# Edge counts of a graph network: the running sums move from VectorE to GpSimd, a stage later

### What does this kernel compute?

```python
msgs = transformed[edge_types, src]
agg = jnp.zeros((N_REL, num_nodes, D_OUT), x.dtype).at[edge_types, dst].add(msgs)
q, k, v = jnp.split(jnp.transpose(agg, (1, 0, 2)) @ in_proj_w.T + in_proj_b, 3, axis=-1)
scores = jnp.einsum('nrhd,nshd->nhrs', q, k) / np.sqrt(hd)   # then softmax, mix of v, projections
```

### What does the change do?

- `Blocks`: the running sum on VectorE goes. ScalarE copies each block's counts out of PSUM as bf16 (`copy`) and stores them as they are in a new tensor `visit_blocks`; there are four copy buffers, and three sets of one-hots in place of two.
- `RunningBlocks`, new, lives in the relation stage: SP fetches each block's counts (162.5 KB), GpSimd adds them to the running sum over *all* blocks (f32, no restart at a new piece), and SP stores each sum (325 KB) in `blocks`. Three buffers each way.
- SP's bring-backs and row stores in that stage move to ScalarE's queue. To make room in SBUF, one group of windows fewer is kept (`KEPT` 17 to 16): 53 windows are spilled in place of 47, and there are nine bring-backs in place of eight.
- The dense sums load f32 sums, and VectorE takes the difference of one block's last sum and the last sum of the block before it, in place of the cast.
- The register loads are packed: TensorE loads one word for a group and takes three numbers out of it, at the group's start; VectorE loads one word in place of two. TensorE does the group's second count between the two window products. Setup makes the words (seven small operations for five).

```diff
+    def copy(self, act, k):
+        s = k % self.COPIES
+        if k >= self.COPIES:
+            act.wait_ge(self.stored[s], 16 * (k // self.COPIES))
+        act.wait_ge(self.counted, k + 1)
+        act.activation(self.copies[:, s, :].rearrange("p (two n) -> p two n", two=2), self.ps[:, k % 2, :, 0:BHALF],
+                       ACT.Copy).then_inc(self.copied, 1)
...
+class RunningBlocks:
+    BROUGHT, SUMS = 3, 3
...
+    def sync(self, sp):
+        for k in range(BV + self.BROUGHT):
+            if k >= self.BROUGHT:
+                sp.wait_ge(self.summed, k - self.BROUGHT + 1)
+            if k < BV:
+                sp.dma_start(self.brought[:, k % self.BROUGHT, :], self.env.visit_blocks[k]).then_inc(self.landed[k % self.BROUGHT], 16)
+            if k >= self.BROUGHT:
+                done = k - self.BROUGHT
+                sp.dma_start(self.env.blocks[done], self.sums[:, done % self.SUMS, :]).then_inc(self.stored[done % self.SUMS], 16)
...
+    def gpsimd(self, pool):
+        pool.memset(self.sums[:, self.SUMS - 1, :], 0.0).then_inc(self.emptied, 1)
+        pool.wait_ge(self.emptied, 1)
+        for k in range(BV):
+            pool.wait_ge(self.landed[k % self.BROUGHT], 16 * (k // self.BROUGHT + 1))
+            if k >= self.SUMS:
+                pool.wait_ge(self.stored[k % self.SUMS], 16 * (k // self.SUMS))
+            if k > 0:
+                pool.wait_ge(self.summed, k)
+            pool.tensor_tensor(self.sums[:, k % self.SUMS, :], self.sums[:, (k - 1) % self.SUMS, :], self.brought[:, k % self.BROUGHT, :],
+                               ALU.add).then_inc(self.summed, 1)
...
                 for g in range(groups):
                     for k in blocks_of(g):
-                        blocks.add_up(v, k)
                         if k + blocks.HOT < BV:
                             blocks.one_hots(v, k + blocks.HOT)
...
             def _(pe):
                 for g in range(groups):
-                    for k in blocks_of(g):
+                    word = pe.value_load(over.slot_words[0:1, g:g + 1], min_val=256, max_val=256 * QUADS * over.per_quad + 255)
...
+                    mine = list(blocks_of(g))
+                    for k in mine[:1]:
                         blocks.count(pe, k)
-                    upto = pe.value_load(over.upto[0:1, end:end + 1], min_val=1, max_val=QUADS * over.per_quad)
-                    first = [pe.value_load(over.slot[0:1, g * step + i:g * step + i + 1], min_val=0, max_val=SLOTS * CHUNKS - chunks)
-                             for i in range(step)]
...
                         mm.then_inc(multiplied, 1)
+                        if i == 0:
+                            for k in mine[1:]:
+                                blocks.count(pe, k)
...
-                        v.tensor_copy(weights[:, t % floats, :, i * BW:(i + 1) * BW],
-                                      raw[:, w % raws, 0:BH * BW].rearrange("p (h d) -> p h d", h=BH)).then_inc(converted, 1)
+                            ins = v.tensor_tensor(block_of, upto(w), upto(w - 1), ALU.subtract)
...
-KEPT = 17
+KEPT = 16
...
+                    if g + 2 < NS - KEPT:
+                        bring_back(g + 2)
                     exps(g)
...
                     copy_weights(g)
+                    if g > 0:
+                        store_rows(g - 1)
```

More of the change, by code:

```diff
@@ L2511 @@
 class Blocks:
-    HOT, SUMS = 2, 3
+    HOT, COPIES = 3, 4
     def __init__(self, env, st, ph):
@@ L2520, in __init__ @@
         self.low = sb(env, st, "block_low", [128, BV, BCHUNKS])
-        self.same = sb(env, st, "block_same", [128, BV])
         self.low_hot = sb(env, st, "low_hot", [128, self.HOT, BCHUNKS, 128], BF16)
         self.cell_hot = sb(env, st, "cell_hot", [128, self.HOT, BCHUNKS, BX], BF16)
-        self.sums = sb(env, st, "block_sums", [128, self.SUMS, BX], U16)
+        self.copies = sb(env, st, "block_copies", [128, self.COPIES, BX], BF16)
         self.ps = ps(env, st, "block_ps", [128, 2, 2, 512])
-        self.landed, self.hot, self.counted, self.summed = [ph.sem() for _ in range(4)]
-        self.stored = [ph.sem() for _ in range(self.SUMS)]
+        self.landed, self.hot, self.counted, self.copied = [ph.sem() for _ in range(4)]
+        self.stored = [ph.sem() for _ in range(self.COPIES)]
     def sync(self, sp):
         env = self.env
-        for tile, kept in ((self.wide, env.block_wide), (self.key, env.block_key), (self.low, env.block_low), (self.same, env.block_same)):
+        for tile, kept in ((self.wide, env.block_wide), (self.key, env.block_key), (self.low, env.block_low)):
             sp.dma_start(tile[:], kept).then_inc(self.landed, 16)
@@ L2567, in store @@
     def store(self, act, k):
-        s = k % self.SUMS
-        act.wait_ge(self.summed, k + 1)
-        act.dma_start(self.env.blocks[k], self.sums[:, s, :]).then_inc(self.stored[s], 16)
+        s = k % self.COPIES
+        act.wait_ge(self.copied, k + 1)
+        act.dma_start(self.env.visit_blocks[k], self.copies[:, s, :]).then_inc(self.stored[s], 16)
     def all_stored(self, act, beyond):
-        for s in range(self.SUMS):
-            act.wait_ge(self.stored[s], 16 * len(range(s, beyond, self.SUMS)))
+        for s in range(self.COPIES):
+            act.wait_ge(self.stored[s], 16 * len(range(s, beyond, self.COPIES)))
@@ L2616, in _ @@
                 for k in range(BV):
-                    blocks.store(act, k)
+                    blocks.copy(act, k)
+                    if k > 0:
+                        blocks.store(act, k - 1)
+                blocks.store(act, BV - 1)
                 blocks.all_stored(act, BV)
@@ L2640, in _ @@
                 v.memset(sums[0:rows, 0:half, :], 0.0).then_inc(cleared, 1)
-                v.memset(blocks.sums[:], 0).then_inc(cleared, 1)
-                v.wait_ge(cleared, 3)
+                v.wait_ge(cleared, 2)
                 for k in range(blocks.HOT):
@@ L3073, in _ @@
                     copy_weights(g)
+                    if g > 0:
+                        store_rows(g - 1)
+                store_rows(NS - 1)
+                for b in range(2):
+                    act.wait_ge(stored[b], 16 * len(range(b, NS, 2)))
             @block.vector
```

105 lines of the change are left out of this document (58 added, 47 removed).

### Where does the old version spend its time?

The page is one execution under the profiler, slowest core; times in us unless marked ns, Lnnn a source line. Parts: engine busy times, 40 slices in busy tenths (PEclk is TensorE's granted clock), DMA queues, the critical chain, the costliest instruction groups (busy, mean ns, idle before and its releaser), DMA issues. The chain is left out here.

```text
span 5253.2 us, 69672 instructions
## 1 busy us (share of the span) xinstructions
PE 4205.7 (80%) x21605; PEld 3233.8 (62%) x21605; DVE 2940.1 (56%) x6142; ACT 1114.1 (21%) x2401; POOL 1407.1 (27%) x1307
## 2 busy tenths in 40 slices
PE   5899975654734777777999975999599999989978
PEld 2566543433533454444899965888488767768855
DVE  4588888887337999997455555000433322233354
ACT  1243330001221000000333322444100333320023
POOL 0477755545343454442000010211300000000011
PEclk9899988996877989999999986999799999999989
DMA  2699966530663444444000012999332100013200
GB/s 72 193 290 286 286 219 182 163 102 25 193 176 117 126 125 127 126 127 145 30 29 7 7 59 94 335 323 322 105 107 69 51 1 0 1 37 104 68 14 25
DMA packets 427613, 639.42 MB, mean 122 GB/s; under 512 B 69887, under 2 KB 346372, under 8 KB 427148
## 3 DMA queue, kind: packets, MB, share of 16 engines
q1 hardware_dynamic: 318538, 392.46, 23.4%
q0 software_dynamic: 62656, 189.33, 12.7%
q10 hardware_dynamic: 46080, 53.27, 2.8%
HBM read 472.35 MB, written 162.56 MB: 121 GB/s over the span
## 5 line engine op out<-in xcount | busy, mean ns | idle before, releaser
L2747 PE MATMUL sum_ps<-table_rows,block_weights 128*125 128x256 f32 x2500 | 564.7, 386 | 37.4 <-DMA table_rows<-k_table 37.4
L2672 PE MATMUL sum_ps<-gathered_rows,hit 128*126 x1376 | 401.3, 443 | 198.5 <-DVE window_sums L2636 159.3
L2747 PEld LDWEIGHTS sum_ps<-table_rows,block_weights 128*125 128x125 f32 x2500 | 464.6, 189 | 137.5 <-issue 70.5
L2502 POOL DMA_INDIRECT gathered_rows<-k_table,src_of_chunk x392 | 405.6, 1035 | 458.3 <-PE sum_ps L2672 327.8
L108 POOL DMA_INDIRECT rows_all<-kv_table,src_of_visit x416 | 440.8, 1060 | 224.7 <-issue 113.3
L2672 PEld LDWEIGHTS sum_ps<-gathered_rows,hit 128*126 128x126 f32 x1376 | 279.8, 213 | 294.6 <-issue 252.3
L2729 DVE CAST block_weights<-raw 128x625 f32<-128x625 uint16 x250 | 183.1, 797 | 373.4 <-PE sum_ps L2747 325.1
L2038 DVE TENSOR_TENSOR y<-out_ps,b 128x256 f32<-128x256 f32 x120 | 50.9, 425 | 553.2 <-PE out_ps L1937 553.2
L2552 PE MATMUL block_ps<-cell_hot,low_hot 128*128 128x325 bf16 x1280 | 241.6, 322 | 146.1 <-DVE cell_hot L2542 144.8
L1101 PE MATMUL ps_sum<-summand,hit 128*125 128x261 f32 x832 | 213.2, 399 | 146.2 <-DVE odd_sums L1061 124.9
L821 PE MATMUL ps_q<-q,hit_t 125*128 x832 | 293.1, 435 | 18.3 <-issue 16.4
(11 more groups left out here) (493 smaller groups left out, 7630.5 us busy)
## 6 DMA issues: line engine op xcount, KB each, us to landing
w<-in_L_ffn_W SPq DMA_DIRECT2D x112, 1024.0 KB
v_kept<-rows_all SPq DMA_DIRECT2D x104, 512.0 KB, 5.1
v_rows<-v_kept SPq DMA_DIRECT2D x104, 512.0 KB, 3.6
blocks<-block_sums ACTq DMA_DIRECT2D x320, 162.5 KB
raw<-blocks SPq DMA_DIRECT2D x250, 162.5 KB, 2.2
w<-in_L_ffn_w SPq DMA_DIRECT2D x64, 256.0 KB, 3.6
b<-in_L_ffn_b SPq DMA_DIRECT2D x88, 128.0 KB, 4.3
y_slots<-y SPq DMA_DIRECT2D x32, 256.0 KB, 4.3
```

The source lines that it names most:

```text
L2502: pool.indirect_dma_start(self.rows[:, (q % SLOTS) * CHUNKS + c, :], None, self.table, bass.IndirectOffsetOnAxis(self.env.src_of_chunk[:, ...
L2672: mm = pe.matmul(sum_ps[0:rows, k % banks, 0:D], hit[:, g % (lead + 1), i * chunks + c, :], gather.rows[:, ds(first[i] + c, 1), :].rearran ...
L2747: mm = pe.matmul(sum_ps[0:P, t % banks, 0:D], weights[0:k, t % floats, h, :], rows[0:k, h, :], start=h == 0, stop=h == BH - 1)
```

### How fast was the old version?

| what | us |
|---|---|
| median of the runs | 5252.61 |
| the profiled execution, its own time | 5254.98 |
| its span, first to last instruction | 5253.2 |
| TensorE products busy in it | 4205.7 |
| VectorE busy | 2940.1 |
| ScalarE busy | 1114.1 |
| GpSimd busy | 1407.1 |
| mean granted clock of TensorE, share of full speed | 0.915 |

### What happened to the run time?

New time over old: 0.9728, so faster.

The changed kernel takes 5109.15 us (median; 5102.78 to 5128.85), the kernel before 5253.38 us in the same comparison: a ratio of 0.9728, 95% interval 0.9697 to 0.9759. The forecast was 5108 us. What was said of VectorE held.

What follows compares the result with a forecast made beforehand. VectorE was taken to bound the window-sum stage, TensorE the relation stage. From 5254.98 us: -230 window-sum, +80 port, +5 dense sums, +1 setup = -144, 5111 us; 5108 us against the runs' median. Own range 5060 to 5160 us.

Steps and rivals of the forecast that it cites:

- VectorE's 256 us: Window-sum stage: VectorE loses 320 running sums at 0.80 us, 256 us, taking its floor to 579 us.
- So what is late next is TensorE: Window-sum stage: TensorE, almost level with VectorE, sets 3.52 us a group, 605 us in all, a gain of 230 us.
- Rival B: Window-sum stage: TensorE keeps a lower clock, 4.25 us a group, gain only 104 us, time 5235 us; chance 0.10.
- The copy on ScalarE, 0.75 us and free: Window-sum stage: copying each block's 128x650 counts from PSUM takes 0.75 us and costs nothing, as ScalarE is idle.
- The additions, 1.4 us each: Relation stage: each of GpSimd's 320 additions of 128x650 takes 1.4 us.
- rival D: Relation stage: mixed bf16 and f32 additions cost GpSimd's slow 3.5 us each, +565 us, time 5594 us; chance 0.10.
- The port, +80 us: Relation stage: GpSimd's additions block VectorE at their shared port, about 4 us a group, 80 us; bounds 0 and 170.
- rival A: Relation stage: the port costs little as transfers slow GpSimd, +15 us, time 5044 us; chance 0.16.
- So it just fits: Relation stage: the additions' loop, 5.4 us for three, 1.8 us each, hides within 1.83 us an addition.
- rival C: Relation stage: transfers set the pace, 2.1 to 2.5 us an addition, +85 to +213 us, say 5180 us; chance 0.08.
- GpSimd's last addition comes after all of TensorE's products: Relation stage: a sign named in advance that would show the prediction wrong.
- Dense sums, +5 us: The two dense sums: reading 325 KB in place of 162.5 KB delays their first blocks and table, 5 us together.

### Why was the prediction right?

The total was right by luck in good part: two errors cancelled, -25 us in the window-sum stage against +30 us in the relation stage, with 12 us of spread ahead of both. And the 80 us came near the relation stage's 110 for another reason than the one given: they were put down to the port, which cost no time of its own, while the additions' loop, put at nothing, set the stage's length.

*VectorE's 256 us.* Right. 320 running sums left VectorE, and the stage went to the 579 us worked out for it, 580.0 us.

*"So what is late next is TensorE": 3.52 us a group.* This step failed, by 25 us. It put TensorE's 1.5 us of idleness in the earlier trace rows down to three register loads of 0.5 us, against the view, which named an addition of VectorE, and added the load that was left to TensorE's products. The loads do stand in that gap, and are longer than was thought (0.65 us each). But with three of them back, the stage is 13 us longer, since they run beside products; with the packed words alone nothing is gained, and TensorE idles longer, waiting for VectorE. An engine that is not the bottleneck idles somewhere, and the length of such a gap is no price of the instructions that stand in it. Rival B fell as well: the granted clock of this stage after the change is 1.00.

*The copy on ScalarE, 0.75 us and free.* Right: 0.71 us.

*The additions, 1.4 us each.* Right: 1.37; rival D is gone.

*The port, +80 us.* Right in kind, 59 us in size. The first and second operation of a pair were to lose 1.5 us together; they lost 0.85 (1.73 less 0.88). The first, given 0.5, lost 0.45 in the mean (57 of 75 were held up). The second, given 1.0 in every pair, lost 1.07 where an addition got in ahead of it, but that was in 28 of 75 pairs, so 0.40 in the mean; only 10 pairs met no addition at all. GpSimd was busy 63% of the time, not 80%. That is 2.55 us a group in place of 4.5; on the other side all 25 groups were hit, not 21. Of the 59 us, 45 are waits, the kind that was forecast at 80; 14 are slower products at a lower granted clock, which the sum did not have. With the same code in two other kernels the 59 us were 42 and 48. No additions, or inputs in PSUM, bring TensorE back to 579 and 585 us. So rival A's small port cost of 15 us was too low, and the upper bound of 170 us far off.

*"So it just fits": 1.8 us for each addition, hidden.* This step failed: the store's landing was taken as 3 us and measured 4.1. The prediction's own loop with that number, (0.1 + 0.8 + 4.1 + 0.1 + 1.4) / 3 = 2.17 us, meets the 2.16 us measured only because two slips cancel: a landing is counted from the issue, so that the store's own issue of 0.4 us stands in the sum twice, and 4.1 us is a median, below the mean of 4.43 (of the 214 stores whose landing the trace has). The means in the trace: 0.43 us from an addition's end to the issue of its store, with the fetch's issue between them, 4.43 to the landing, 0.22 to the next addition, 1.37 for it: 6.45 us for three, 2.15 each. 320 of them take 690 us, longer than TensorE's part even with the port's delay in it, and leave a tail of 51 us. This is rival C, given 0.08, at the lower end of its range; the prediction's own sign of error ("GpSimd's last addition comes after all of TensorE's products") is what the trace shows. And because the additions ended the stage, the port's 59 us cost no time of their own: without them the tail is longer by as much as the product comes earlier.

*Dense sums, +5 us.* About right: 1 us later in the first and 3 in the second; the subtraction takes 0.805 us.

### What carries over to other kernels?

When work is moved behind another stage, work out the length of its own loop (issue, landing, wait, operation, divided by the buffers) with the landing time that the transfers will have in each other's company, in the mean, the issue counted once, and compare it with the stage it hides behind. Two delays that lie beside each other hide one another in experiments that take away one: here 1 and 38 us, where both together gave 91. And a gap of an engine that isn't the bottleneck is not priced by the instructions found in it.

### What did the runs show of the hardware?

Landing times grew with company. In medians, a fetch of 162.5 KB landed in 2.2 us before the change, and in 3.6 to 4.2 us beside the stores; a store of 325 KB in 3.2 us when issued ahead of the fetch, 4.1 behind it, and 4.7 to 5.0 where the transfers came closest. Those are three kernels, two with four buffers each way and one with three and no additions, that met the same 1.81 to 1.83 us for 0.5 MB, at 290 to 294 GB/s and a DMA share of 0.88 to 0.89.

TensorE's clock was not what set the window-sum stage. Long windows of it in the kernel before, and in the one with the packed words alone:

```profile
1700.00:2400.00 700.00, 512.71 (x2229) 340.26 (x2228) 664.88 (x1776) 0.00 (x0) 341.90 (x330) 0.90 0.43 126
```
```profile
1700.00:2400.00 700.00, 454.11 (x2213) 293.21 (x2212) 660.14 (x1765) 0.00 (x0) 331.32 (x326) 0.98 0.45 125
```

Nearly the same products took TensorE 513 us at a granted clock of 0.90 and 454 at 0.98, both means over stretches at 1.2 and 2.4 GHz, and the stage was equally long. Why the clock stood higher with the packed words, where TensorE had less to do by its busy time, no run here shows.
